# The second attention of a four-layer kernel: two heads' scores in 64-row tiles of TensorE

## The chip, the cores and the metric

The kernel runs on one core of a Trainium2 chip. The metric is the device time of one launch in microseconds. TensorE multiplies matrices into PSUM banks, VectorE (DVE), ScalarE (ACT) and GpSimd (POOL) work element by element, and SyncE (SP) issues most transfers. Each engine has its own in-order program, and they wait for one another on semaphores.

## The reference

Four blocks follow each other on x of 8 sequences x 512 tokens x 128 features, each with a residual and a layer norm: an attention with relative positions, a mixture of experts with two experts per token, a second attention, and a mixture of experts with fixed capacity. The change concerns the second attention (16 heads of 8 features; P, Z per query and head, j the position of the key):

```
mixed_q, mixed_k, mixed_v = x @ wq + bq, x @ wk + bk, x @ wv + bv
c = tanh(mixed_q @ wfq + bfq + (mean(mixed_q) @ wfg + bfg))
P, Z = sigmoid(sum(c * up)) * 512, sigmoid(sum(c * uz)) * 512
G = -(j - P)**2 * 2 / Z**2        
scores = q k^T / sqrt(8) + G;  probs = softmax(scores);  out = (probs v) @ wo + bo
```

## The kernel before

The function gauss_attention_phase computes the second attention, a sequence (a "batch") at a time. q and k are split into a high and a low half-precision part, and G, a polynomial in j, is folded into the same product: of every head the contraction has 32 rows, namely 3 x 8 rows of q parts against k parts and 8 rows of coefficients against constant key rows (the last of them carries the negated row maximum against ones). A group g is 4 heads. Before the change qop holds the 4 x 32 rows of a group on 128 partitions, and kop has for every head of the group a copy in which the rows of the other three heads are zero, so that each scores matmul contracts over all 128 rows.

Work is laid out in slots by schedule (L1113): a batch has 16 slots `at`, g = at // 4, s = at % 4, each in two halves. In a slot "head" is the scores of head s of group g (four matmuls a_s of 128 queries x 512 keys, L1287, two in each half, into the two banks s_ps; VectorE takes each one's row maximum, L1476, and its semaphore max_done frees the bank). "unit" is, six slots behind, the transposed scores of one block of 128 keys of a group: in each half two matmuls a_st (L1305) of two heads into st_ps[half], which ScalarE turns into exponentials (L1407); then, at the end of half 1, the value block of the block before (value, eight matmuls a_pv in 32-column tiles, L1318). The order on TensorE is written out in scores (L1290): S, a_st, a_st, S in each half. The first six slots of batch 0 have no unit; the closing "tail" has six slots with units and no heads.

Between the halves (table MIDDLE, slots 4, 8, 9, 10, 12) and after half 1 (table END, 13 of the 16 slots) one shared step uses the bank misc: preparation of the next batch (XT, Q, K, GB, F, PZ, CF, V), the transposes of the maxima (nm0 to nm3, L1341), the context results of the batch before (ctx0 to ctx3, L1327, CT, OUT). In slot 10 VectorE adds the residual and takes the statistics of the layer norm between its halves.

SP stores the parts into DRAM (spread, L1176; spread_coef, L1186: seven stores a batch) and loads them back as rows (gather, L1191: one DMA into qop and four into kop per group). minus_max (L1217) brings the negated maxima into qop; TensorE needs them two slots later. At the phase's start VectorE clears kop (L1428) ahead of its other setup steps, SP loads the constant key rows (L1172), and the first token step on VectorE (L1445) comes after all of its setup. The weights of this attention are loaded by SP during the first attention (L375) and split by GpSimd at the start of the second block (L1008).

The lines that set the order on TensorE (head_scores waits for max_done of bank c % 2, and the last line is followed by the unit's two a_st):

```
for c in range(2 * half, 2 * half + 2):
    if head:
        head_scores(*head, c)
    ...
    if c % 2 == 0:
        ...
```

## Time and profile before

| | |
|---|---|
| median of 3 runs | 1862.6 us (1861.72 to 1862.92) |
| profiled execution | 1862.57 us, of it the span 1860.8 us |
| TensorE matmuls busy | 1528.1 us, 82% of the span |
| VectorE busy | 1318.0 us, 71% |
| ScalarE busy | 930.7 us, 50% |
| GpSimd busy | 958.6 us, 52% |

All rows are of this profiled execution. A duration of a matmul contains the time in which the next one is already running, so busy time of TensorE is more than the time its order takes. PE is TensorE, PEld its loads of weights, SPq the queue in which SP issues DMAs. An arrow in brackets names what an engine's idle time waited for. PEclk is the granted clock of TensorE, 1.00 for 2.4 GHz and 0.50 for 1.2 GHz.

### The profile page before, as it was taken

What the parts mean: (1) busy time and instruction counts of PE and PEld (TensorE: products, weight loads), DVE (VectorE), ACT (ScalarE), POOL (GpSimd) and SP (SyncE); (2) the same over time, 40 slices, a digit from 0 to 9 for tenths busy, and PEclk for the clock granted to TensorE, in tenths of its full rate; (3) what the DMA queues carried; (4) which work ended last, traced back from release to release, by engine and by line L of the source; (5) the groups of instructions that cost most, each with busy time, mean ns of one, the idle gap of its engine ahead of it and who ended that gap; (6) DMA issues with size and microseconds to landing.
All of it is one profiled execution on the core that took longest, in us unless ns stands there. A gap on an engine that the chain in (4) does not pass through costs nothing. (4 is left out here: it accounts for less than half of the span.)

```text
span 1860.8 us, 37543 instructions
## 1 busy us (share of the span) xinstructions
PE 1528.1 (82%) x11749; PEld 863.8 (46%) x11749; DVE 1318.0 (71%) x3018; ACT 930.7 (50%) x1985; POOL 958.6 (52%) x1481
## 2 busy tenths in 40 slices
PE   5899989899898989999678888489989998996050
PEld 3566656565565656666446655123333333323050
DVE  4777777777777777777678888377777777784115
ACT  2555555555555555555324443166666666665010
POOL 3877777777787777777625555212111211100625
PEclk8999999999999999999779999599999999998575
DMA  5000000000000000000000000410101010100117
GB/s 166 7 0 2 0 0 0 0 0 0 0 0 0 0 0 0 0 0 0 1 1 1 0 0 0 133 31 28 37 20 35 27 36 22 35 11 16 29 32 73
DMA packets 38861, 34.53 MB, mean 19 GB/s; under 512 B 6124, under 2 KB 35042, under 8 KB 38690
## 3 DMA queue, kind: packets, MB, share of 16 engines
q1 hardware_dynamic: 34946, 28.07, 5.1%
q0 software_dynamic: 2048, 2.77, 1.7%
q10 hardware_dynamic: 1824, 3.15, 0.5%
q8 instruction: 23, 0.38, 0.1%
q14 instruction: 20, 0.16, 0.0%
HBM read 22.43 MB, written 12.85 MB: 19 GB/s over the span
## 5 line engine op out<-in xcount | busy, mean ns | idle before, releaser
L532 ACT ACTIVATE prob<-score_ps,nmax 128x512 f32<-128x512 f32 (+3 forms) x512 | 265.2, 528 | 285.5 <-DVE nmax L587 282.3
L1476 DVE TENSOR_REDUCE a_nm<-a_s 128x1 f16<-128x512 f32 x512 | 324.3, 687 | 59.5 <-PE a_s L1287 58.6
L1407 ACT ACTIVATE a_pt<-a_st 128x1024 f32<-128x1024 f32 x256 | 260.5, 1021 | 116.4 <-PE a_st L1305 112.8
L1287 PE MATMUL a_s<-a_kop,a_qop 128*128 128x512 f16 x512 | 198.6, 389 | 54.4 <-DVE a_nm L1476 37.2
L587 DVE TENSOR_REDUCE nmax<-score_ps 128x1 f32<-128x512 f32 (+3 forms) x512 | 221.1, 481 | 12.6 <-PE score_ps L438 6.8
L129 POOL TENSOR_TENSOR gate<-mhalf 128x1 f32<-128x1 f32 (+1 forms) x340 | 67.4, 198 | 285.0 <-ACT k L558 172.0
L451 PE MATMUL pt_ps<-ident,prob 128*128 128x128 f32 x1280 | 192.7, 282 | 21.5 <-DVE pt L610 17.7
L451 PEld LDWEIGHTS pt_ps<-ident,prob 128*128 128x128 f32 x1280 | 143.8, 143 | 76.4 <-DVE pt L610 49.2
L615 DVE SCALAR_TENSOR_TENSOR q<-proj_ps,q_bias,q_mult 128x512 f32<-128x512 f32 x130 | 97.5, 750 | 107.7 <-PE proj_ps L406 101.4
L688 POOL TENSOR_TENSOR q_l<-q,q_h 128x512 f16<-128x512 f32 x130 | 153.8, 1183 | 10.8
L688 POOL TENSOR_TENSOR k_l<-k,k_h 64x512 f16<-64x512 f32 x130 | 150.4, 1157 | 10.9
L435 PE MATMUL score_ps<-k_h,q_h 128*128 128x512 f16 (+3 forms) x512 | 154.5, 302 | 1.8 <-POOL q_l L688 0.2
L603 DVE TENSOR_SCALAR prob<-prob,rsum 128x128 f32<-128x128 f32 (+3 forms) x256 | 153.9, 661 | 2.3
L462 PE MATMUL pv_ps<-pt,v 128*64 128x512 f32 (+3 forms) x1024 | 154.1, 444 | 0.6 <-issue 0.6
L436 PE MATMUL score_ps<-k_l,q_h 128*128 128x512 f16 (+3 forms) x512 | 154.0, 301 | 0.0
L437 PE MATMUL score_ps<-k_h,q_l 128*128 128x512 f16 (+3 forms) x512 | 153.8, 300 | 0.0
L987 POOL TENSOR_TENSOR hid_l<-hid,hid_h 128x512 f16<-128x512 f32 x65 | 97.1, 1494 | 107.1 <-DVE hid_h L955 107.1
L1305 PE MATMUL a_st<-a_qop,a_kop 128*128 128x512 f16 x512 | 151.7, 379 | 0.2
L891 ACT ACTIVATE hid<-fps,b_cols 128x512 f32<-128x512 f32 x130 | 86.3, 687 | 127.3 <-PE fps L851 127.3
L1287 PEld LDWEIGHTS a_s<-a_kop,a_qop 128*128 128x128 f16 x512 | 50.6, 99 | 189.6 <-DVE a_nm L1476 155.4
L1318 PE MATMUL a_pv<-a_pt,a_vaug 128*32 128x512 f32 x1024 | 136.4, 604 | 0.7 <-ACT a_pt L1407 0.7
L715 POOL TENSOR_SCALAR prob<-prob,rsum 128x128 f32<-128x128 f32 (+3 forms) x256 | 131.0, 527 | 0.0
(344 smaller groups left out, 3537.8 us busy)
## 6 DMA issues: line engine op xcount, KB each, us to landing
a_qop<-q_parts SPq DMA_DIRECT2D x32, 128.0 KB
a_kop<-k_parts SPq DMA_DIRECT2D x128, 24.0 KB
x_tok<-in_L_attn_input_dram SPq DMA_DIRECT2D x4, 512.0 KB, 12.4
e_w<-in_L_ffn_w_dram SPq DMA_DIRECT2D x1, 2048.0 KB, 8.4
q_parts<-a_q_h SPq DMA_DIRECT2D x16, 128.0 KB
k_parts<-a_k_h SPq DMA_DIRECT2D x16, 128.0 KB
out_dram<-c_res SPq DMA_DIRECT2D x8, 256.0 KB
w_raw<-in_L_attn_qkv_dram ACTq DMA_DIRECT2D x1, 1536.0 KB, 7.0
```

Of the source, the lines that this page charges most:

```text
L435: nc.tensor.matmul(o, q_h[h][:, qs], m.k_h[h][:, 0:w], start=True, stop=False)
L436: nc.tensor.matmul(o, q_h[h][:, qs], m.k_l[h][:, 0:w], start=False, stop=False)
L437: nc.tensor.matmul(o, q_l[h][:, qs], m.k_h[h][:, 0:w], start=False, stop=False)
L451: mm = nc.tensor.transpose(pt_ps[at % 2][:, col + (c - j) * P:col + (c - j + 1) * P], prob[h][:, P_OFF[c] + j * P:P_OFF[c] + (j + 1) * P], ...
L462: mm = nc.tensor.matmul(pv_ps[64 * h:64 * h + 64, j * P:S], v32[:, j, 64 * h:64 * h + 64], pt[h][:, J_OFF[j]:J_OFF[j] + S - j * P], start= ...
L532: ins = nc.scalar.activation(prob[h][:, P_OFF[c]:P_OFF[c] + w], score_ps[u][:, col:col + w], ACT.Exp, bias=nmax[h][:, c:c + 1], accum_out= ...
L587: ins = nc.vector.tensor_reduce(nmax[h][:, c:c + 1], score_ps[u][:, col:col + P * (c + 1)], AX.X, ALU.max, negate=True)
L603: ins = nc.vector.tensor_scalar(pr, pr, rsum[h][:, c:c + 1], P_SCALE, ALU.mult, ALU.mult)
L688: return nc.gpsimd.tensor_tensor(lo, src, hi, ALU.subtract)
L1287: nc.tensor.matmul(s_ps[k][:, :], qop[:, g, c * P:(c + 1) * P], kop[:, hh, g, :], start=True, stop=True).then_inc(s_mm[k], 1)
L1407: nc.scalar.activation(pt[kc % 2][r][:, :, :], st_ps[r][:, :, :], ACT.Exp, scale=1.0 / SC).then_inc(exp_done[r], 1)
L1476: nc.vector.tensor_reduce(nm[g % 2][:, c, hh:hh + 1], s_ps[c % 2][:, :], AX.X, ALU.max, negate=True).then_inc(max_done[c % 2], 1)
```

## The change

A head's 32 rows get a 64-row tile of their own, with 32 rows of zeros below. qop and kop become [128, 2, 4, 512]: heads 0 and 1 of a group lie on partitions 0 and 64 of the first half, heads 2 and 3 on those of the second. A scores matmul contracts over 64 rows. In each half of a slot TensorE issues one scores matmul of two heads each, from rows 0 to 63 and 64 to 127, into the two banks, then the two a_st, also from the two row halves, and in half 1 the value block. A slot computes two query blocks of two heads instead of four of one. The counts of matmuls, maxima and exponentials stay. Features keep their natural order, so the rearranged loads and casts of the weights become plain ones (12 DMAs fewer). The constant key rows are stored once into DRAM and come with the gather. A group's gather takes four DMAs of 64 KB instead of one of 128 KB and four of 24 KB; the negated maxima take two DMAs instead of one. VectorE clears the zero rows of qop and kop with four memsets instead of clearing kop with one. Its core:

```diff
@@ -370,22 +370,17 @@
 
             loads = 0
 
-            def load(dst, src, scattered=False):
+            def load(dst, src):
                 nonlocal loads
-                sp.dma_start(dst, src, allow_slow_non_contiguous=scattered).then_inc(m.a_loaded, 16)
+                sp.dma_start(dst, src).then_inc(m.a_loaded, 16)
                 loads += 16
 
             for k, name in ((0, "wq"), (1, "wk"), (2, "wv"), (4, "wo")):
                 load(m.a_w[:, k, :], io[f"L1_attn_{name}"])
             for dst, name in ((m.a_w[:, 3, :], "wfq"), (m.a_wfg[:, :], "wfg")):
-                for g in range(4):
-                    load(dst[32 * g:32 * g + 32, :], io[f"L1_attn_{name}"].rearrange("(g h d) n -> g d h n", h=4, d=D1)[g])
-            for k, name in enumerate(("bq", "bk")):
-                for g in range(4):
-                    load(m.a_cols[32 * g:32 * g + 32, k:k + 1],
-                         io[f"L1_attn_{name}"].rearrange("(g h d a) -> g d h a", h=4, d=D1, a=1)[g], scattered=True)
-            for k, name in enumerate(("bfq", "bfg")):
-                load(m.a_cols[:, 2 + k:3 + k], io[f"L1_attn_{name}"].rearrange("(p a) -> p a", a=1))
+                load(dst[:, :], io[f"L1_attn_{name}"])
+            for k, name in enumerate(("bq", "bk", "bfq", "bfg")):
+                load(m.a_cols[:, k:k + 1], io[f"L1_attn_{name}"].rearrange("(p a) -> p a", a=1))
...
             for k in range(5):
-                raw, hi, lo = (t[:, k, :] for t in (m.a_w, m.a_w_h, m.a_w_l))
-                if k < 2:
-                    raw = raw.rearrange("p (g h d) -> p g d h", g=4, h=4)
-                    hi, lo = (t.rearrange("p (g d h) -> p g d h", g=4, h=4) for t in (hi, lo))
-                matrices.append((raw, hi, lo))
+                matrices.append(tuple(t[:, k, :] for t in (m.a_w, m.a_w_h, m.a_w_l)))
...
-        coef = sb("a_coef", [P, QC, G, 8, G], F16)
-        qop = sb("a_qop", [P, G, S], F16)
-        kop = sb("a_kop", [P, G, G, S], F16)
+        coef = sb("a_coef", [P, QC, G, G, 8], F16)
+        qop = sb("a_qop", [P, 2, G, S], F16)
+        kop = sb("a_kop", [P, 2, G, S], F16)
...
+        OP_LOADS = 4 * 16
+        NM_LOADS = 2 * 16
         PARTS = 7 * 16
-        q_dram = nc.dram_tensor("q_parts", (4, 32, G, S), F16).ap()
-        k_dram = nc.dram_tensor("k_parts", (3, 32, G, S), F16).ap()
+        q_dram = nc.dram_tensor("q_parts", (H1, 4, D1, S), F16).ap()
+        k_dram = nc.dram_tensor("k_parts", (H1, 4, D1, S), F16).ap()
...
+        head_rows = lambda hh: slice(64 * (hh % 2), 64 * (hh % 2) + 64)
...
@@ -1166,12 +1159,9 @@
                                  (m.e_w2[:, :, :, :], io["L1_ffn_w2"].rearrange("e (c p) d -> p e c d", p=P)),
                                  (m.e_wg[:, :], io["L1_ffn_gate_w"])):
                     sp.dma_start(dst, src).then_inc(m.e_loaded, 16)
-                sp.wait_ge(kzero, 1)
-                for hh in range(G):
-
-                    sp.dma_start(kop[96 + hh:P:G, hh, :, :],
-                                 io["c_key_rows"].unsqueeze(1).to_broadcast([8, G, S])).then_inc(kconst, 16)
-                sp.wait_ge(kconst, 16 * G)
+                sp.dma_start(k_dram[:, 3, :, :], io["c_key_rows"].unsqueeze(0).to_broadcast([H1, D1, S])).then_inc(kconst, 16)
+                sp.wait_ge(kconst, 16)
+                sp.wait_ge(op_zero, 2)
 
             def spread(nb):
 
@@ -1179,23 +1169,23 @@
                 for g in range(G):
                     sp.wait_ge(op_in[g], OP_LOADS * nb)
                 for n, src in ((0, q_h), (1, q_h), (2, q_l)):
-                    sp.dma_start(q_dram[n].rearrange("r g n -> g r n"), src[:, :]).then_inc(parts_out, 16)
+                    sp.dma_start(q_dram[:, n, :, :], src[:, :]).then_inc(parts_out, 16)
                 for n, src in ((0, k_h), (1, k_l), (2, k_h)):
-                    sp.dma_start(k_dram[n].rearrange("r g n -> g r n"), src[:, :]).then_inc(parts_out, 16)
+                    sp.dma_start(k_dram[:, n, :, :], src[:, :]).then_inc(parts_out, 16)
 
             def spread_coef(kind, b, nb):
                 sp.wait_ge(misc_out, use(kind, b, "CF") + 1)
-                sp.dma_start(q_dram[3].rearrange("r g n -> g r n"), coef_t[:, :]).then_inc(parts_out, 16)
+                sp.dma_start(q_dram[:, 3, :, :], coef_t[:, :]).then_inc(parts_out, 16)
                 sp.wait_ge(parts_out, PARTS * (nb + 1))
...
             def gather(nb, g):
                 if not (isinstance(nb, int) and nb == 0):
 
                     sp.wait_ge(st_mm[1], 16 * (nb - 1) + 4 * g + 4)
-                sp.dma_start(qop[:, g, :], q_dram[:, :, g, :].rearrange("t r n -> (t r) n")).then_inc(op_in[g], 16)
-                for hh in range(G):
-                    sp.dma_start(kop[hh:96:G, hh, g, :],
-                                 k_dram.rearrange("t (d h) g n -> (t d) h g n", h=G)[:, hh, g, :]).then_inc(op_in[g], 16)
+                for rows, parts in ((qop, q_dram), (kop, k_dram)):
+                    for j in range(2):
+                        sp.dma_start(rows[64 * j:64 * j + 32, :, g, :],
+                                     parts[G * g + j:G * g + G:2].rearrange("h t d n -> (t d) h n")).then_inc(op_in[g], 16)
...
             def minus_max(kind, b, _, g):
                 sp.wait_ge(misc_out, use(kind, b, f"nm{g}") + 1)
-                sp.dma_start(qop[P - G:P, g, :], nm_t[g % 2][:, :]).then_inc(nm_in[g], 16)
+                for t in range(2):
+                    sp.dma_start(qop[31:P:64, t, g, :], nm_t[g % 2][2 * t:2 * t + 2, :]).then_inc(nm_in[g], 16)
...
@@ -1275,36 +1266,35 @@
                 shared(kind, b, "CF")
                 for c in range(QC):
                     mm = nc.tensor.transpose(misc16[:, c * P:(c + 1) * P],
-                                             coef[:, c, :, :, :].rearrange("p g t h -> p (g t h)"), ident16[:, :])
+                                             coef[:, c, :, :, :].rearrange("p g h t -> p (g h t)"), ident16[:, :])
                 mm.then_inc(misc_mm, 1)
 
-            def head_scores(b, g, hh, c):
-
-                if hh == 0 and c == 0:
+            def head_scores(b, g, s, half):
+
+                if s == 0 and half == 0:
                     pe.wait_ge(op_in[g], OP_LOADS * (b + 1))
-                k = c % 2
-                pe.wait_ge(max_done[k], 2 * (16 * b + 4 * g + hh) + c // 2)
-                nc.tensor.matmul(s_ps[k][:, :], qop[:, g, c * P:(c + 1) * P], kop[:, hh, g, :], start=True,
-                                 stop=True).then_inc(s_mm[k], 1)
+                c = 2 * (s % 2) + half
+                for k in range(2):
+                    r, t = head_rows(k), s // 2
+                    pe.wait_ge(max_done[k], 2 * (16 * b + 4 * g + s) + half)
+                    nc.tensor.matmul(s_ps[k][:, :], qop[r, t, g, c * P:(c + 1) * P], kop[r, t, g, :], start=True,
+                                     stop=True).then_inc(s_mm[k], 1)
 
             def scores(half, head, unit):
 
 
-                for c in range(2 * half, 2 * half + 2):
-                    if head:
-                        head_scores(*head, c)
-                    if not unit:
-                        continue
+                if head:
+                    head_scores(*head, half)
+                if unit:
                     b, g, kc, first = unit
-                    if c == 0 and kc == 0:
-                        pe.wait_ge(nm_in[g], 16 * (b + 1))
-                    if c % 2 == 0:
-                        r = c // 2
-                        pe.wait_ge(exp_done[r], 16 * b + 4 * g + kc)
-                        for i in range(2):
-                            mm = nc.tensor.matmul(st_ps[r][:, i, :], kop[:, 2 * r + i, g, kc * P:(kc + 1) * P], qop[:, g, :],
-                                                  start=True, stop=True)
-                        mm.then_inc(st_mm[r], 1)
+                    if half == 0 and kc == 0:
+                        pe.wait_ge(nm_in[g], NM_LOADS * (b + 1))
+                    pe.wait_ge(exp_done[half], 16 * b + 4 * g + kc)
+                    for i in range(2):
+                        r = head_rows(i)
+                        mm = nc.tensor.matmul(st_ps[half][:, i, :], kop[r, half, g, kc * P:(kc + 1) * P], qop[r, half, g, :],
+                                              start=True, stop=True)
+                    mm.then_inc(st_mm[half], 1)
                 if unit and half and not first:
                     value(*((b, g, kc - 1) if kc else (b, g - 1, QC - 1) if g else (b - 1, G - 1, QC - 1)))
 
...
@@ -1425,8 +1415,11 @@
         def _(dve):
             def setup():
                 steps = Steps(dve, ln_dve)
-                nc.vector.memset(kop[:, :, :, :].rearrange("p a b n -> p (a b n)"), 0.0).then_inc(kzero, 1)
-                nc.vector.memset(coef[:, :, :, :, :].rearrange("p c g t h -> p (c g t h)"), 0.0)
+                for rows in (qop, kop):
+                    for j in range(2):
+                        zero = nc.vector.memset(rows[64 * j + 32:64 * j + 64, :, :, :].rearrange("p a b n -> p (a b n)"), 0.0)
+                    zero.then_inc(op_zero, 1)
+                nc.vector.memset(coef[:, :, :, :, :].rearrange("p c g h t -> p (c g h t)"), 0.0)
...
@@ -1466,15 +1459,17 @@
             def maxima(half, head, unit):
                 if not head:
                     return
-                b, g, hh = head
-                n = 16 * b + 4 * g + hh
-                if hh == 0 and half == 0:
-
-                    dve.wait_ge(nm_in[(g + 2) % G], 16 * (b + 1) if g >= 2 else 16 * b)
-                for c in range(2 * half, 2 * half + 2):
-                    dve.wait_ge(s_mm[c % 2], 2 * n + c // 2 + 1)
-                    nc.vector.tensor_reduce(nm[g % 2][:, c, hh:hh + 1], s_ps[c % 2][:, :], AX.X, ALU.max,
-                                            negate=True).then_inc(max_done[c % 2], 1)
+                b, g, s = head
+                n = 16 * b + 4 * g + s
+                if s == 0 and half == 0:
+
+                    dve.wait_ge(nm_in[(g + 2) % G], NM_LOADS * (b + 1) if g >= 2 else NM_LOADS * b)
+                c = 2 * (s % 2) + half
+                for k in range(2):
+                    hh = 2 * (s // 2) + k
+                    dve.wait_ge(s_mm[k], 2 * n + half + 1)
+                    nc.vector.tensor_reduce(nm[g % 2][:, c, hh:hh + 1], s_ps[k][:, :], AX.X, ALU.max,
+                                            negate=True).then_inc(max_done[k], 1)
...
                 pool.wait_ge(cent_done, nb + 1)
                 for (x, y_, total, slots) in ((z, z, ca, (0, 1)), (ca[:, :, :], c, cb, (3,)), (cb[:, :, :], c, cc, (5,))):
                     for n in slots:
-                        nc.gpsimd.tensor_tensor(coef[:, :, :, n, :], by_group(x), by_group(y_), ALU.mult)
+                        nc.gpsimd.tensor_tensor(coef[:, :, :, :, n], by_group(x), by_group(y_), ALU.mult)
                     steps.step(nc.gpsimd.tensor_tensor(total[:, :, :], x, y_, ALU.mult))
                 for hi, lo, t in ((0, 2, ca), (3, 4, cb), (5, 6, cc)):
-                    last = nc.gpsimd.tensor_tensor(coef[:, :, :, lo, :], by_group(t[:, :, :]), coef[:, :, :, hi, :], ALU.subtract)
+                    last = nc.gpsimd.tensor_tensor(coef[:, :, :, :, lo], by_group(t[:, :, :]), coef[:, :, :, :, hi], ALU.subtract)
                 last.then_inc(coef_done, 1)
```

## Rows read from the trace of the kernel before

**Rows 1.** The page's first part: busy us (share) xinstructions per engine.
```profile
PE 1528.1 (82%) x11749; PEld 863.8 (46%) x11749; DVE 1318.0 (71%) x3018; ACT 930.7 (50%) x1985; POOL 958.6 (52%) x1481
```

**Rows 2.** Groups by line, 1100-1760 us: count; busy, mean; idle before.
```profile
L1476 DVE TENSOR_REDUCE a_nm<-a_s 128x1 f16<-128x512 f32 x512 | 324.3, 687 | 59.5 <-PE a_s L1287 58.6
...
L1287 PE MATMUL a_s<-a_kop,a_qop 128*128 128x512 f16 x512 | 198.6, 389 | 54.4 <-DVE a_nm L1476 37.2 <-DMA a_kop<-k_parts 9.9 <-issue 1.0
L1305 PE MATMUL a_st<-a_qop,a_kop 128*128 128x512 f16 x512 | 151.7, 379 | 0.2
L1318 PE MATMUL a_pv<-a_pt,a_vaug 128*32 128x512 f32 x1024 | 136.4, 604 | 0.7 <-ACT a_pt L1407 0.7
```

**Rows 3.** Timeline of one slot, TensorE and VectorE: start us, us, instruction.
```profile
1388.24 0.38 PE L1287 MATMUL a_s<-a_kop,a_qop 128*128 128x512 f16 x1
...
1388.65 2.54 DVE L1476 TENSOR_REDUCE a_nm<-a_s 128x1 f16<-128x512 f32 x4 [1.27 <-PE a_s L1287]
...
1388.89 0.91 PE L1287 MATMUL a_s<-a_kop,a_qop 128*128 128x512 f16 x2
...
1390.07 0.38 PE L1287 MATMUL a_s<-a_kop,a_qop 128*128 128x512 f16 x1
...
1390.37 1.06 PE L1318 MATMUL a_pv<-a_pt,a_vaug 128*32 128x512 f32 x8
...
1391.37 0.39 PE L1287 MATMUL a_s<-a_kop,a_qop 128*128 128x512 f16 x1
```

**Rows 4.** Timeline of slot 13, where VectorE first uses a context result.
```profile
1427.54 2.51 DVE L1476 TENSOR_REDUCE a_nm<-a_s 128x1 f16<-128x512 f32 x4
...
1428.28 0.39 PE L1287 MATMUL a_s<-a_kop,a_qop 128*128 128x512 f16 x1 [0.41 <-DVE a_nm L1476]
...
1429.25 1.07 PE L1318 MATMUL a_pv<-a_pt,a_vaug 128*32 128x512 f32 x8
```

**Rows 5.** Timeline of slot 4, begun at 1391.37: its value block.
```profile
1393.62 1.06 PE L1318 MATMUL a_pv<-a_pt,a_vaug 128*32 128x512 f32 x8
```

**Rows 6.** Timeline: first scores matmul of slot 11, after slot 10.
```profile
1419.72 0.39 PE L1287 MATMUL a_s<-a_kop,a_qop 128*128 128x512 f16 x1 [1.06 <-DVE a_nm L1476]
```

**Rows 7.** Timeline of TensorE, second block: 32-row matmuls, then a full one.
```profile
953.86 0.63 PE L841 MATMUL fps<-b_l,comb_t_h 32*128 32x512 f16 x1
954.29 0.63 PE L842 MATMUL fps<-b_h,comb_t_l 32*128 32x512 f16 x1
954.85 0.61 PE L849 MATMUL fps<-xt_h,w_h 128*128 128x512 f16 x1
```

**Rows 8.** Timeline of the phase's start: VectorE, SP's queue, TensorE.
```profile
1163.94 3.47 DVE L1428 MEMSET a_kop<- 128x4096 uint32 x1 [1.20 <-PEq L736]
...
1168.46 0.69 DVE L1445 TENSOR_TENSOR a_xt_l<-a_misc,a_xt_h 128x512 f16<-128x512 f32 x1
...
1185.06 0.51 SPq L1188 DMA_DIRECT2D q_parts<-a_coef_t  x1
1191.54 0.34 SPq L1195 DMA_DIRECT2D a_qop<-q_parts  x1
...
1196.47 1.04 PE L1287 MATMUL a_s<-a_kop,a_qop 128*128 128x512 f16 x2 [9.92 <-DMA a_kop<-k_parts]
```

**Rows 9.** Windows: length, TensorE busy (count), PEclk, DMA share, GB/s.
```profile
950.00:952.00 2.00, 2.00 (x6) 0.50 0.00 0
1188.00:1190.00 2.00, 0.00 (x0) 0.50 0.27 96
1208.00:1210.00 2.00, 1.15 (x4) 0.81 0.00 0
1212.00:1214.00 2.00, 1.30 (x4) 1.00 0.01 2
```

**Rows 10.** Timeline of ScalarE in the tail.
```profile
1683.93 3.90 ACT L1407 ACTIVATE a_pt<-a_st 128x1024 f32<-128x1024 f32 x4 [0.51 <-PE a_st L1305]
```

**Rows 11.** Timeline of SP's queue in slot 4: the negated maxima.
```profile
1393.74 0.61 SPq L1219 DMA_DIRECT2D a_qop<-a_nm_t  x1
```

More of the change, by code:

```diff
@@ L1070, in gauss_attention_phase @@
         names = lambda *a: [sem("a_" + n) for n in a]
-        setup_done, kzero, kconst, vset = names("setup_done", "kzero", "kconst", "vset")
+        setup_done, op_zero, kconst, vset = names("setup_done", "op_zero", "kconst", "vset")
         misc_mm, misc_out = names("misc_mm", "misc_out")
@@ L1079, in gauss_attention_phase @@
         nm_in = [sem(f"a_nm_in{g}") for g in range(G)]
-        OP_LOADS = (1 + G) * 16
+        OP_LOADS = 4 * 16
+        NM_LOADS = 2 * 16
         PARTS = 7 * 16
-        q_dram = nc.dram_tensor("q_parts", (4, 32, G, S), F16).ap()
-        k_dram = nc.dram_tensor("k_parts", (3, 32, G, S), F16).ap()
+        q_dram = nc.dram_tensor("q_parts", (H1, 4, D1, S), F16).ap()
+        k_dram = nc.dram_tensor("k_parts", (H1, 4, D1, S), F16).ap()
         PREP = ["XT", "Q", "K", "GB", "F", "PZ", "CF", "V"]
@@ L1218, in minus_max @@
                 sp.wait_ge(misc_out, use(kind, b, f"nm{g}") + 1)
-                sp.dma_start(qop[P - G:P, g, :], nm_t[g % 2][:, :]).then_inc(nm_in[g], 16)
+                for t in range(2):
+                    sp.dma_start(qop[31:P:64, t, g, :], nm_t[g % 2][2 * t:2 * t + 2, :]).then_inc(nm_in[g], 16)
             schedule(sp, {"setup": setup, "prepared": prepared, "slot": slot, "nm": minus_max})
             for g in range(G):
-                sp.wait_ge(nm_in[g], 16 * B)
+                sp.wait_ge(nm_in[g], NM_LOADS * B)
             sp.wait_ge(m.e_loaded, 48)
@@ L1414, in maxima @@
             def maxima(kind, b, _, g):
-                act.wait_ge(nm_in[(g + 2) % G], 16 * (b + 1) if g >= 2 else 16 * b)
+                act.wait_ge(nm_in[(g + 2) % G], NM_LOADS * (b + 1) if g >= 2 else NM_LOADS * b)
                 used(kind, b, f"nm{g}")
```

## The prediction

> **What bounds the kernel now.** I read the page's first part, then the groups by line of the second attention, then the order of time inside single slots, where the answer lies. The page puts TensorE at 82% of the span and VectorE at 71% [rows 1]. The change touches the second attention only, from the first scores matmul at 1196.47 us [rows 8] to the tail around 1684 [rows 10]: 8 batches of 16 slots, and six slots and closing steps more. By lines, its costliest groups are 512 row maxima on VectorE at 687 ns, 512 scores matmuls (a_s, L1287) at 389 ns, 512 transposed scores (a_st, L1305) at 379 ns, and the value matmuls (a_pv, L1318) [rows 2]. Summed like this TensorE looks full. It is not: durations of matmuls overlap. In a slot the first scores matmul starts at 1388.24 and the second at 1388.89 with two a_st between them, so one 512-column matmul costs (0.65)/3 = 0.22 us of TensorE's order, not 0.38 [rows 3].
>
> Inside that slot I call S0 the start of the first scores matmul (1388.24), D0 the start of VectorE's four maxima (1388.65) and V the start of the value block (1390.37). There are only two banks a_s, so the third scores matmul S2 needs the first maximum and the fourth S3 the second. The pair of rows "1388.89 x2, 0.91 long" ends at 1389.80, and less one duration of 0.38 S2 began at 1389.42: 0.77 after D0, against 0.22 if TensorE's columns had set it. A maximum comes every 2.54/4 = 0.63 us. S3 comes at 1390.07, V 0.30 later, and V plus 1.00 is the next S0 [rows 3]. So the period of a slot is S0, D0 (+0.41), V (D0 + 1.72), + 1.00 for the value block, + the shared matmul of the slot. In the slot where a context result delays VectorE it is the same: S2 at D0 + 0.74, V at D0 + 1.71 [rows 4]. The hinge is that S2 and its two a_st run in the time of the second maximum: S2, a_st, a_st, S3 take 0.65 and the maximum 0.63, and both end together.
>
> **The change part by part.** The sum is made against the profiled run, 1862.57 us (span 1860.8), practically the median of 1862.6.
>
> *Order in a half slot.* Before: S, a_st, a_st, S. After: both scores matmuls (one 64-row tile each, banks 0 and 1), then both a_st as a pair, then in half 1 the value block. In half 1 the first tile waits for the first maximum and starts at about D0 + 0.75 as now; the second waits for the second maximum, D0 + 0.75 + 0.63 = D0 + 1.38. TensorE is in order, so the a_st pair, which needed nothing, is now queued behind that wait, and the value block behind the pair. If the pair runs side by side: V = D0 + 1.38 + 0.22 + 0.31 = D0 + 1.91, against D0 + 1.72 [rows 3, 4]. Cost 0.19 us, on the path. The columns saved (four of eight issues, 0.86 us) fall where TensorE waited anyway.
>
> Per batch of 16 slots, by where each slot's half 1 starts: 12 slots are paced by VectorE as in [rows 3, 4]: 12 x 0.19 = 2.28. Three slots (4, 8, 12) have the transposes of the maxima between the halves: V is S0 + 2.25 there [rows 5], after the change 0.41 + 1.91 = 2.32, so 3 x 0.07 = 0.21. In slot 10 the next S0 waits 1.06 us for VectorE [rows 6], so nothing is lost.
>
> *Changes of tile shape.* S and a_st now have another shape than the shared matmuls. Nothing here shows 64-row tiles; the nearest is the end of a run of 32-row matmuls, where the next full one starts 0.56 us on instead of 0.43 [rows 7]: 0.13. A bound from below is 0. One from above is 0.14: a matmul's duration exceeds its issue by 0.389 - 0.22 = 0.17, so the value matmuls' 604 ns are 0.43 of issue, four abreast twice are 0.86, and the block takes 1.00 with its change of shape [rows 2, 3]. I take 0.13. Changes around a shared matmul between the halves lie in the time of the first maximum. Of the 13 slots that end in a shared matmul, in 6 VectorE or ScalarE must first use its result, which hides it; 7 pay: 0.91. The Trainium skill, "TensorEngine Tiling (Array Packing)", Key Properties, says that changing the tiling mode drains the engine; this row agrees in sign, and the rule speaks against the change.
>
> *Do two tiles run side by side?* The value block does it with 32-column tiles: 8 matmuls of mean 604 ns lie in 1.06 us [rows 2, 3]. For row tiles I take the same. The Trainium skill, "TensorE: Matmul & The Clock Gate", Part 3, gives about 4 ns from one tile's start to the next's in another row group; by it the pair costs 0.22, as I took.
>
> So 2.28 + 0.21 + 0.91 = 3.4 us a batch. Batch 0 has scored units in 10 of its slots, the others in all 16: 122/16 = 7.6 batches, 25.9 us.
>
> *Start.* VectorE's clearing grows from one memset of 4096 words (3.47 us) to four of 2048 words (6.9), and the first token step waits behind it at 1168.46; so the coefficients come 3.5 us later: their store, issued at 1185.06, moves to 1188.6. It is covered: the gather starts only at 1191.54, as the seven stores of 128 KB drain at 96 GB/s with a DMA share of 0.27 [rows 8, 9]. In the other order (cover gone) it costs 3.5. A group's gather has four DMAs instead of five, about 0.7 us less ahead of the first scores at 1196.47. I take 0, bounds -1 and +3.5. The Trainium skill, "DMA: Bandwidth & Descriptors", How many engines (k), lets the outermost size set the number of engines: 4 before, 16 after. The 0.27 agrees; by it the stores drain sooner, which makes the cover for later coefficients thinner and gains nothing.
>
> *Clock at the start.* It is low until about 1209 [rows 9]; with half-height tiles spread between waits it may stay low until value blocks start. A slot with a value block costs some 1.5 us more at half clock (the block alone 0.86). I take +2, bounds 0 and +6.
>
> *Tail.* Six slots without scores, where ScalarE runs four exponentials in 3.90 us without a gap [rows 10]. TensorE's pairs save at most 0.43 a slot, 2.6; I take -1, bounds 0 and -2.6.
>
> *At nothing:* the second DMA of the negated maxima costs SP one more issue of 0.61 us [rows 11]. Behind it in SP's queue stand the gathers and the spreading. The reader is the a_st at the start of the second slot on, more than one whole slot (3.1 us) later. If that cover went, TensorE would wait 0.6 us in four slots a batch. The fewer loads are issued by SP early in the first attention, and first waited for when it has ended. The plain instead of the rearranged casts on GpSimd are not on its critical work. Counts of maxima, exponentials and value matmuls stay.
>
> Sum: 25.9 + 0 + 2 - 1 = 26.9, so 1889.5 us. Its own range: without the shape term and with tiles 0.04 quicker, 12 x 0.15 x 7.6 = 13.7, so 1876; with 0.06 more between the tiles and the upper bounds at the start, 1901.
>
> **The rivals.** (a) *The tiles run one after the other.* The pair then costs another 0.22 on the path in all 122 slots: +27, 1916. For it: no row shows row tiles, and the 32-row matmuls before 954.29 follow each other at 0.43 [rows 7], but those all use the same rows of the array. Against it: the value block.
>
> (b) *Faster: TensorE's own order is the bound.* The page's 82% and the 389 ns mean [rows 1, 2] read like that. The place is S0 to V. If S2 waited for no maximum, the pairs would save 4 x 0.22 = 0.86 less 0.13: 122 x 0.73 = 89 us, 1774. It decides where TensorE reaches S2 later than D0 + 0.77. Only [rows 5] comes near (V 0.12 later than S0 + 0.41 + 1.72); a saving in three or four slots of that sort would give 1855 at most. The Trainium skill's Tiling page, Theoretical Speedup, promises up to 2x for contractions of 64 and less; that is this rival. Its Performance Considerations, PSUM Bottleneck, warn that reading PSUM then binds, which is what [rows 3] show already now.
>
> (c) *The clock falls.* Now it is 1.00 even where single scores matmuls stand 0.6 us apart (1212 to 1214), but it stayed at 0.50 under 32-row matmuls without a gap (950 to 952) [rows 9]. So 64-row tiles with waits between them may go either way. One or two slots a batch at half clock add 1.75 each: some 8 x 2 x 1.75 = 28, 1917; the whole stage, 122 x 1.75 = 214, 2103.
>
> (d) *No net effect:* a 64-row tile is over sooner than a 128-row one, a few hundredths twice on the path, and shape changes are free: 1862 to 1866. No row bears it out.
>
> **How the numbers follow.** Forecast 0.59, (a) 0.12, (c) 0.10 partly and 0.03 wholly, (b) 0.09, (d) 0.07. The predicted time is the forecast's. The range takes in (d), (a) and the partial (c): 1860 to 1920, which leaves out (b) and the full (c), 0.12, and a little beyond. This kernel's runs can tell about 0.2% (3.7 us) from no change: faster 0.09, same 0.07, slower 0.84.
>
> **What would show it.** In the changed trace: in half 1 the two scores tiles start 0.6 us apart, in half 0 together; a_st pair starts and ends within 0.3 us; V at D0 + 1.9; slots like [rows 3] last 3.3 instead of 3.1 us; TensorE's busy share falls, VectorE's total stays, and the idle time before a_s by the maxima grows. The a_st at 0.22 apart shows (a); V before D0 + 1.72 shows (b); PEclk below 1.00 after 1230 us shows (c). I am wrong if the second scores tile in half 1 does not wait for the second maximum, or if the value block is not the next thing behind it.

## The result and the profile after

The changed kernel takes 1893.51 us (median of 4 runs, 1889.76 to 1896.15) against 1862.16 us of the kernel before beside it: ratio 1.0164, 95% interval 1.0151 to 1.0178, some 31 us slower. The profiled execution took 1895.43 us, of it the span 1893.7 us.

First the page's busy times and the groups of the second attention (count; busy us, mean ns; idle before them), which answer to [rows 1, 2].

```profile
PE 1503.4 (79%) x11749; PEld 825.6 (44%) x11749; DVE 1317.8 (70%) x3021; ACT 931.0 (49%) x1985; POOL 959.1 (51%) x1481
...
L1471 DVE TENSOR_REDUCE a_nm<-a_s 128x1 f16<-128x512 f32 x512 | 319.7, 685 | 83.0 <-PE a_s L1280 81.5
...
L1280 PE MATMUL a_s<-a_kop,a_qop 64*128 64x512 f16 x512 | 161.6, 410 | 104.6 <-DVE a_nm L1471 99.3 <-DMA a_kop<-k_parts 4.1 <-issue 0.8
```

VectorE's work is the same, TensorE is busy 24.7 us less, and what it no longer does has become idle time: TensorE's idle before a_s for the maxima went from 37.2 to 99.3 us, and VectorE waits for the scores 81.5 instead of 58.6 us. Less work on TensorE, more time: that speaks for the order and not for the columns, which the experiments below test.

One slot, TensorE and VectorE (start us, us, instruction), against [rows 3]:

```profile
1387.60 0.39 PE L1280 MATMUL a_s<-a_kop,a_qop 64*128 64x512 f16 x2
...
1387.83 0.38 PE L1295 MATMUL a_st<-a_qop,a_kop 64*128 64x512 f16 x2
1388.03 2.49 DVE L1471 TENSOR_REDUCE a_nm<-a_s 128x1 f16<-128x512 f32 x4 [0.82 <-PE a_s L1280]
...
1388.78 0.39 PE L1280 MATMUL a_s<-a_kop,a_qop 64*128 64x512 f16 x1 [0.57 <-DVE a_nm L1471]
...
1389.37 0.39 PE L1280 MATMUL a_s<-a_kop,a_qop 64*128 64x512 f16 x1 [0.21 <-DVE a_nm L1471]
1389.38 0.60 PE L1295 MATMUL a_st<-a_qop,a_kop 64*128 64x512 f16 x2
...
1389.91 1.06 PE L1308 MATMUL a_pv<-a_pt,a_vaug 128*32 128x512 f32 x8
```

In half 0 two tiles start together (x2, 0.39 us long together) and the a_st pair 0.23 us later: they run side by side. In half 1 the second scores tile waits for the second maximum and starts 0.59 us after the first; the a_st, which wait for nothing of their own (in half 0 they follow the scores at once), start with it and not before, and the value block stands behind them at D0 + 1.88 (1388.03 to 1389.91). Before it was D0 + 1.72.

For the length of a batch I use a mark that comes once in each: GpSimd's first step of the layer norm. Before, then after, the first and the last of the seven that are a batch apart or nearly so:

```profile
1294.47 0.20 POOL L135 TENSOR_TENSOR a_ve<-a_mv,ln_eps 128x4 f32<-128x4 f32 x1
1356.82 0.20 POOL L135 TENSOR_TENSOR a_ve<-a_mv,ln_eps 128x4 f32<-128x4 f32 x1
...
1663.25 0.20 POOL L135 TENSOR_TENSOR a_ve<-a_mv,ln_eps 128x4 f32<-128x4 f32 x1 [13.97 <-DVE a_mv L114]
```

```profile
1304.47 0.21 POOL L135 TENSOR_TENSOR a_ve<-a_mv,ln_eps 128x4 f32<-128x4 f32 x1
1370.21 0.19 POOL L135 TENSOR_TENSOR a_ve<-a_mv,ln_eps 128x4 f32<-128x4 f32 x1
1437.51 0.20 POOL L135 TENSOR_TENSOR a_ve<-a_mv,ln_eps 128x4 f32<-128x4 f32 x1
...
1697.22 0.20 POOL L135 TENSOR_TENSOR a_ve<-a_mv,ln_eps 128x4 f32<-128x4 f32 x1 [14.41 <-DVE a_mv L114]
```

A batch took 62.3 us. Now one takes 65.7, the next 67.3; over the six intervals it is 392.75 against 368.78 us, 24.0 more. From the end of the second block (I take the start of VectorE's last step in it, x_tok<-x_tok,f_mv,f_rstd: 1161.63 us before, 1161.38 us after) to the first mark it is 143.09 against 132.84, 10.2 more; from the last of these marks to the tail's own (1738.43 and 1703.84) 41.2 against 40.6.

Why the batches are uneven is seen in windows (length; busy and count of PE, PEld, DVE, ACT, POOL; PEclk; DMA share, GB/s) and in TensorE's timeline in the first of the falls among them:

```profile
1360.00:1380.00 20.00, 16.97 (x116) 5.60 (x108) 14.99 (x38) 11.11 (x14) 4.16 (x12) 0.91 0.00 0
1380.00:1400.00 20.00, 15.21 (x108) 4.21 (x104) 13.82 (x25) 12.31 (x15) 0.91 (x2) 1.00 0.16 42
1400.00:1420.00 20.00, 15.70 (x90) 3.40 (x90) 13.52 (x23) 12.45 (x15) 5.50 (x8) 0.91 0.06 17
...
1401.37 0.39 PE L1280 MATMUL a_s<-a_kop,a_qop 64*128 64x512 f16 x1 [1.48 <-DVE a_nm L1471]
...
1403.71 0.61 PE L1236 MATMUL a_misc<-a_xt_h,a_w_h 128*128 128x512 f16 x1
...
1405.11 0.61 PE L1280 MATMUL a_s<-a_kop,a_qop 64*128 64x512 f16 x2
```

0.91 over 20 us is a fall to 1.2 GHz (matmuls take 0.61 instead of 0.39); from 1400 to 1410 us PEclk is 0.83, so this one lasted 3.4 us. Before, PEclk stayed at 1.00 from about 1209 us into the tail, 1700 us. Now it is 0.50 until about 1226 us, and then falls ten times, once or twice in all batches but one (1236, 1270, 1308, 1372, 1403, 1441, 1506, 1536, 1639, 1700 us): all but the first in slot 11, two or three microseconds after the mark above, or in slot 2, the one behind XT. What TensorE did before it: in slot 2 it had waited 1.48 us for VectorE, its longest wait there, and in slot 11 three times (0.90, 0.21, 0.21), before every scores tile but one. The same waits brought no fall in the batch from 1572 to 1636 us (0.90 at 1572.31, 1.48 at 1601.45): what decides between them stays open.

### The profile page after: what moved, and what is told of

Same layout as the page of the kernel before. It is cut to its first block and busy times, and to the rows that moved or that the text cites. A ratio compares the mean times of both kernels' runs of the same rounds, so it can differ in the third digit from the quotient of the medians.

```text
span 1893.7 us, 37537 instructions
## 1 busy us (share of the span) xinstructions
PE 1503.4 (79%) x11749; PEld 825.6 (44%) x11749; DVE 1317.8 (70%) x3021; ACT 931.0 (49%) x1985; POOL 959.1 (51%) x1481
## 3 DMA queue, kind: packets, MB, share of 16 engines
q0 software_dynamic: 2048, 2.77, 1.6%
## 5 line engine op out<-in xcount | busy, mean ns | idle before, releaser
L1471 DVE TENSOR_REDUCE a_nm<-a_s 128x1 f16<-128x512 f32 x512 | 319.7, 685 | 83.0 <-PE a_s L1280 81.5
L1280 PE MATMUL a_s<-a_kop,a_qop 64*128 64x512 f16 x512 | 161.6, 410 | 104.6 <-DVE a_nm L1471 99.3
L1280 PEld LDWEIGHTS a_s<-a_kop,a_qop 64*128 64x128 f16 x512 | 37.2, 93 | 252.7 <-DVE a_nm L1471 202.0
L1308 PE MATMUL a_pv<-a_pt,a_vaug 128*32 128x512 f32 x1024 | 144.1, 636 | 1.1 <-ACT a_pt L1397 0.9
L1521 POOL TENSOR_TENSOR a_vaug<-a_v,a_bv 128x128 f32<-128x128 f32 x32 | 14.4, 453 | 234.9 <-PE a_pv L1308 139.3
```

Of the source, the lines that this page charges most:

```text
L1280: nc.tensor.matmul(s_ps[k][:, :], qop[r, t, g, c * P:(c + 1) * P], kop[r, t, g, :], start=True, stop=True).then_inc(s_mm[k], 1)
L1471: nc.vector.tensor_reduce(nm[g % 2][:, c, hh:hh + 1], s_ps[k][:, :], AX.X, ALU.max, negate=True).then_inc(max_done[k], 1)
```

## The experiments

Each is the changed or the previous kernel with a small edit. In the pieces of code, + is added and - taken out.

**The order alone, taken back.** The 64-row tiles stay; the a_st pair moves between the two scores tiles.

```
                 if head:
-                    head_scores(*head, half)
+                    head_scores(*head, half, 0)
                 if unit:
...
                     mm.then_inc(st_mm[half], 1)
+                if head:
+                    head_scores(*head, half, 1)
```

> The changed kernel with the order of the kernel before inside a half slot: first scores tile, the a_st pair, second scores tile. Everything else as changed. Theory A (the pair and the value block are queued behind the second tile's wait for the second maximum): the value block starts 0.2 us earlier against the start of the maxima (about 1.7 instead of 1.9), 122 times, so about 1870, and nearer 1865 if the clock then falls less often. Rival B (the loss is in the shapes, the clock and the transfers, not in the order): 1888 to 1894.

1862.27 us, ratio 1.000 (0.999 to 1.001): all 31 us are gone, somewhat more than expected.

```profile
1391.46 2.49 DVE L1472 TENSOR_REDUCE a_nm<-a_s 128x1 f16<-128x512 f32 x4 [1.35 <-PE a_s L1279]
...
1392.22 0.39 PE L1279 MATMUL a_s<-a_kop,a_qop 64*128 64x512 f16 x1 [0.57 <-DVE a_nm L1472]
1392.22 0.59 PE L1294 MATMUL a_st<-a_qop,a_kop 64*128 64x512 f16 x2
1392.81 0.39 PE L1279 MATMUL a_s<-a_kop,a_qop 64*128 64x512 f16 x1
1393.13 1.06 PE L1309 MATMUL a_pv<-a_pt,a_vaug 128*32 128x512 f32 x8
```

The value block is at D0 + 1.67. The marks of the layer norm stand 61.7 us apart (1298.30 to 1360.01), 0.65 less than before: 12 slots by the 0.05 us that V gained. That is all that the halved columns bring in this order. The start takes it back: to the first mark it is 138.4 us against 132.8, with the clock low for 17 us longer, as in the changed kernel, and two falls (1234 and 1265 us).

**The order alone, put into the kernel before,** with its 128-row matmuls: both scores matmuls of a half, then both a_st.

> The kernel before with only the new order inside a half slot: both scores matmuls, then both a_st, all of 128 rows. Theory A: the value block now comes two a_st later, 0.40 us a slot in 119 to 122 slots, about 1910, and the granted clock stays 1.00. Rival B: 1862 to 1866.

1903.38 us, ratio 1.0222 (1.0205 to 1.0239): slower than with 64-row tiles, and with the clock at 1.00 from 1208 us into the tail.

```profile
1388.64 2.49 DVE L1477 TENSOR_REDUCE a_nm<-a_s 128x1 f16<-128x512 f32 x4 [1.24 <-PE a_s L1287]
...
1389.99 0.39 PE L1287 MATMUL a_s<-a_kop,a_qop 128*128 128x512 f16 x1 [0.21 <-DVE a_nm L1477]
1390.22 0.59 PE L1306 MATMUL a_st<-a_qop,a_kop 128*128 128x512 f16 x2
1390.74 1.06 PE L1319 MATMUL a_pv<-a_pt,a_vaug 128*32 128x512 f32 x8
```

V is at D0 + 2.10, 0.38 later than before, and a batch takes 67.3 us (1300.44, 1367.78). So the order costs 5.0 us a batch by itself; the pair side by side gives 0.22 of the 0.38 back in each slot. The order costs time whatever the tile, by the wait in front of the pair.

**Cover against the clock.** In the changed kernel the a_st pair of half 0 is issued three times in slots s = 1, 2, 3, where TensorE waits anyway; the repeats compute the same results.

```
-                    for i in range(2):
+                    repeats = 1 if half or not head or head[2] == 0 else 3
+                    for i in [0, 1] * repeats:
```

> The changed kernel, in which the a_st pair of half 0 is issued three times instead of once in the slots with s = 1, 2, 3, in the time in which TensorE waits for the first maximum; the results are the same. Theory C (of the loss, 10 to 13 us are ten falls of the clock to 0.50 of some 3.5 us each): no fall after the clock has risen once, 1880 to 1884, and less spread between runs. Rival (the falls cost nothing, since VectorE paces the slots): 1892 to 1896.

1882.34 us, ratio 1.0105 (1.0089 to 1.0122), against 1.0164 of the changed kernel: more work, 11.2 us less time. The windows that read 0.91 above:

```profile
1360.00:1380.00 20.00, 16.83 (x131) 6.33 (x129) 17.08 (x41) 10.99 (x14) 4.61 (x13) 1.00 0.11 32
1380.00:1400.00 20.00, 16.57 (x113) 4.57 (x114) 13.53 (x24) 13.55 (x18) 1.66 (x4) 1.00 0.05 14
...
1300.93 0.20 POOL L135 TENSOR_TENSOR a_ve<-a_mv,ln_eps 128x4 f32<-128x4 f32 x1
1365.66 0.20 POOL L135 TENSOR_TENSOR a_ve<-a_mv,ln_eps 128x4 f32<-128x4 f32 x1
```

No fall is left in the stage until its tail, and each full batch takes 64.7 us. That is the price of order and shape without the clock: 64.7 - 62.3 = 2.4 us a batch. One interval of the changed kernel without a fall has the same length (1571.80 to 1636.51); the other full ones are 1.0 us longer for one fall, 2.6 for two, 3.9 where one of the two was of 6.8 us. Over the six intervals the clock makes 392.75 - 383.67 = 9.1 us. The gain in the whole, 11.2 us, has a part from the start too, where the clock rose sooner (it was low for 58.0 instead of 64.9 us).

Beside it the first experiment's batch of 61.7 us shows what the order alone is worth: 3.0 us a batch, an estimate of 23 us over 7.6 batches. The rest of its 31 us is in falls that do not come: three before the tail instead of ten.

**The value block behind half 0,** in the changed kernel's order, in all slots.

> The changed kernel with the value block after half 0 instead of after half 1. Theory A carried on (what stands between the second maximum and the next slot is the cost, and TensorE has 0.5 to 0.7 us free before the first maximum of a slot is done): the value block lies beside two maxima, and a slot comes near VectorE's own time, about 2.9 us instead of 3.3: about 1845, at most 1860. Rival: the value block waits there for the exponentials of the slot before, and half 1 comes later by as much as is gained: 1885 to 1900.

1867.67 us, ratio 1.0032 (1.002 to 1.0045): 26 us faster than the changed kernel, but 23 us slower than expected and 8 beyond the outer end. A full batch takes 60.8 to 62.0 us, though slots 2, 5 and 6 last 3.1 us in it, against 3.8, 3.8 and 3.4 before. Three things take time back, of which the timeline shows the first two; none of them was tested by itself:

```profile
1377.81 0.38 PE L1331 MATMUL a_misc<-a_ident,a_nm 128*4 128x128 f16 x4 [1.34 <-DVE a_nm L1471]
...
1389.73 1.07 PE L1308 MATMUL a_pv<-a_pt,a_vaug 128*32 128x512 f32 x8 [0.31 <-ACT a_pvs L1402]
```

The transposes nm3 stand at the end of slot 15, where the value block had covered the wait for the last maxima; that is open now, 1.34 us. In s = 3 the value block waits for the cast of a_pvs. And the clock falls once or twice a batch (1292, 1299, 1353, 1360 us and so on); the batches with one fall are the ones of 60.8. The expectation looked at the plain slot only.

**The same with the better order, and without those slots.** The first experiment's order; the value block behind half 0 except in s = 3 and in slot 10, where it stays.

```
-                if unit and half and not first:
+                if unit and half == value_half(unit[1], unit[2]) and not first:
+            def value_half(g, kc):
+                return int(kc == 1 or (g, kc) == (1, 0))
```

> The changed kernel in the order of e1_order (scores tile, a_st pair, scores tile in both halves), with the value block behind half 0 instead of half 1 except in slots 3, 7, 11, 15 (where it waits for the cast of a_pvs, and where the maxima's transposes and OUT stand) and in slot 10 (where VectorE takes the statistics). e4_value_half0 with the block in half 0 in all slots had plain slots of 2.9 to 3.2 us but came to 1867.7 us: its trace shows nm3 waiting 1.3 us for the last maxima of slot 15, the value block of s = 3 waiting for a_pvs, and 62.7 us of half clock. Theory: those three took back what the shorter slots gave; two are gone here, so 1845 to 1860 us, with falls of the clock left. Rival: the slot with the value block between the halves is no shorter once the clock is counted, because TensorE's order of one slot is the bound: 1862 to 1870.

1825.39 us, ratio 0.9797 (0.9781 to 0.9813): 37 us less than with the first experiment's order alone, and 20 below the low end of what was expected.

```profile
1292.16 0.21 POOL L135 TENSOR_TENSOR a_ve<-a_mv,ln_eps 128x4 f32<-128x4 f32 x1
1347.73 0.21 POOL L135 TENSOR_TENSOR a_ve<-a_mv,ln_eps 128x4 f32<-128x4 f32 x1
...
1360.12 1.07 PE L1312 MATMUL a_pv<-a_pt,a_vaug 128*32 128x512 f32 x8
1360.26 4.96 DVE L1475 TENSOR_REDUCE a_nm<-a_s 128x1 f16<-128x512 f32 x8
1361.12 0.39 PE L1279 MATMUL a_s<-a_kop,a_qop 64*128 64x512 f16 x1
```

A batch takes 55.6 us, against 62.3 before; two of the five full ones take 57.1, and in each of these the clock fell once. The 1.0 us of the value block now lies where TensorE waited for the first maximum: VectorE runs through two slots (x8) without a gap. Only now is there a use for the columns that the tiles save.

**The kernel before with its value block so moved,** 128-row matmuls, nothing else.

> The kernel before (128-row tiles), with its value block behind half 0 in the same slots as in e6_mixed, and nothing else. Tells whether what e6_mixed gains belongs to the 64-row tiles or to the place of the value block. TensorE's work of a plain slot is 4 scores and 4 a_st matmuls of 0.22 us and the value block of 1.0 us, 2.8 us in all against slots of 3.13 us; with 64-row tiles the first is 0.8 us less in each slot. Theory: the place of the value block helps both, here by less as TensorE has less room: 1848 to 1862 us, with no fall of the clock, as TensorE is busy nearly throughout. Rival: TensorE is the bound once the block stands between the halves and VectorE waits for the third scores tile: 1870 to 1900.

1843.22 us, ratio 0.9895 (0.9878 to 0.9911); marks at 1290.54 and 1349.36 us, 58.8 us a batch.

```profile
1389.80 0.39 PE L1287 MATMUL a_s<-a_kop,a_qop 128*128 128x512 f16 x1
...
1390.22 1.34 DVE L1479 TENSOR_REDUCE a_nm<-a_s 128x1 f16<-128x512 f32 x2 [0.63 <-PE a_s L1287]
```

Here TensorE starts its matmuls one behind the other and VectorE waits for the scores; from 1350 to 1400 us TensorE is busy 48.4 of 50 us, against 46.4 in the kernel with the tiles. Both kernels have the order S, a_st, a_st, S, so in the batches the tiles, with the loads that feed them, are what parts the two. Of the 6.8 us that a batch got shorter in the experiment above, 3.5 belong to the place of the value block alone and 3.3 to the 64-row tiles on top of it. The tiles are worth 18 us where TensorE's order is the bound, which it was not before.

**Order and repeats together,** two kernels: the first experiment's order in half 1, the a_st pair of half 0 three times or twice.

> The changed kernel with two edits at once. In half 1 the a_st pair stands between the two scores tiles, as in e1_order; in half 0 the a_st pair is issued three times in the slots s = 1, 2, 3, as in e3_repeats (the repeats compute the same results). Theory: the two causes are separate, the in-order wait of the second scores tile (e1_order took it away and fell to 1862.3 us with 34.9 us of half clock left in its trace) and the clock that falls while TensorE waits (e3_repeats held it and gained 11 us). Then both together give 1862.3 less most of what the remaining falls cost: 1850 to 1858 us, faster than the kernel before by 0.2 to 0.6%, and no fall of the granted clock between the start and the tail. Rival: the gain of e1_order is itself one of the clock (its order gives TensorE less idle time in one piece), so that the two don't add: 1862 or more. A second rival: the repeats in half 0, now without slack behind them, come onto the path: 1865 to 1880.

> As e5_order_repeats (in half 1 the a_st pair between the two scores tiles), but with the a_st pair of half 0 issued twice instead of three times in the slots s = 1, 2, 3. e5 had no fall of the clock between 1238 and 1701 us and yet took 1864.7 us. Theory: its third pair was too much: the repeats end 1.05 us after the slot's first scores tile, and the first scores tile of half 1 comes 0.1 us after the maximum that releases it, which over some 11 slots and 8 batches takes back the 9 us that the clock gives. One pair less ends 0.4 us sooner and is clear of it: 1853 to 1859 us. Rival: the clock is worth next to nothing once the order of e1_order stands (its falls lie where TensorE waits for VectorE anyway): 1861 to 1864.

With three: 1864.69 us, ratio 1.0008 (0.9998 to 1.0017). With two: 1858.95 us, ratio 0.9986 (0.9977 to 0.9995). Both have no fall between 1238 and 1696 us. The theory of the first (1850 to 1858) fell. A batch takes 61.9 us with three pairs (1298.39 to 1360.33) and 61.7 with two (1296.04 to 1357.72), as it does without repeats where no fall comes: the third pair does come onto the path, as the second rival had it, with 0.26 us a batch. The 3.3 us that two pairs gain over none are all there at the first mark, 135.1 against 138.4 us from the end of the second block (1160.98 and 1159.91 us). By the first maxima of the slots 2.4 of them are there at slot 8 of the first batch: the clock had risen at 1218.4 instead of 1224.1 us. The fall at 1265 us made one slot last 5.11 us (1262.91 to 1268.02) where with two pairs it lasts 3.83 (1261.97 to 1265.80). The one at 1610 us cost 0.9. So a fall costs about a microsecond in this order too; there are only few. The number of the second theory (1853 to 1859) came, at its slow end. The reason that it gave, the third pair on the path, holds, but is worth less than its 9 us; the rest of the 5.7 us between the two is not attributed.

**The memsets.** In the changed kernel, then in the one of 1825.4 us, the clearing of the zero rows is moved on VectorE behind the first token step; in the second of them that of qop alone, and that of kop behind the gate bias. SP's wait for them moves to just before the first gathers.

```
                     nc.vector.tensor_tensor(lo[:, :], misc[:, :], hi[:, :], ALU.subtract).then_inc(misc_out, 1)
+                    if kind == "prep0":
+                        zeros()
```

> The changed kernel with the four memsets of the zero rows moved on VectorE from the start of the phase to behind the first xt_l, and SyncE's wait for them moved to just before the first gathers. Theory: the memsets delayed xt_l by 4.4 us and through it all of the phase's start (1172.88 us against 1168.46 us before); behind xt_l they are hidden by the stores of the parts, so the phase starts some 4 us earlier and the kernel takes 1888.5 to 1890.5 us. Rival: something else in the start is late next (the DMAs of the parts, the low clock at the start): a gain under 1 us, 1892.5 or more.

> e6_mixed (1825.4 us) with the memsets of the zero rows moved on VectorE: the two of a_qop behind the first xt_l, the two of a_kop behind the first gate bias, SyncE's wait for them just before the first gathers. In e8_memset_late all four stood behind xt_l and ended at 1178.34, right ahead of the gate bias at 1178.38: what is due next was late by them, and the start gained 2.6 us instead of 4.4 us. Theory: two by two each fits into an idle stretch of VectorE (6.0 us behind xt_l, 4.75 us behind the gate bias), and the start gains 4.4 us: 1820.5 to 1822.5 us. Rival: the stores and gathers of the operands or the low clock of the start hold the first scores as before: 1823 to 1825.5.

The first gives 1891.67 us (1890.37 to 1895.77; ratio 1.0151, 1.0134 to 1.0168), a gain of 1.8 us, between the theory's number and the rival's, and not parted from nothing: the interval overlaps that of the changed kernel. Its trace has the first maximum 2.7 us sooner after the end of the second block, and takes part of that back in the fall at 1235 us, which lasted 10.2 instead of 3.4 us. The second gives 1813.67 us, ratio 0.974 (0.9726 to 0.9754), 11.7 us less than without, more than twice the expectation. VectorE in it:

```profile
1167.98 1.76 DVE L1436 MEMSET a_qop<- 32x2048 uint32 x1 [0.48 <-issue]
...
1172.90 0.16 DVE L1455 SCALAR_TENSOR_TENSOR a_gbias<-a_misc,a_bf 128x1 f32<-128x1 f32 x1 [0.92 <-PE a_misc L1255]
1173.54 1.76 DVE L1436 MEMSET a_kop<- 32x2048 uint32 x1 [0.48 <-issue]
```

The start is 6.2 us shorter and not 4.4, because the kernel before had a memset ahead of the first token step too; nothing waits for them now. And the clock rises 13.6 us sooner after the end of the second block (1212.1 against 1227.4 us, the two profiles being 1.6 us apart there): to the first mark it is 7.2 us less in all. Another 2.9 lie between the first mark and the seventh (331.7 against 334.6 us), where one interval instead of three is 1.5 us longer for a fall. The rest of the 11.7 is not attributed. This kernel beats both, by 2.6% and 4.2%.

## Why the prediction was right, and where only its sum was

The forecast of 1889.5 us stands 4.0 us from the median, inside its own range of 1876 to 1901. The direction and the mechanism were right; that the number is so close is partly luck, as two of its terms were off by more than that, in opposite directions. By its steps:

*What bounds the kernel.* Right. VectorE's maxima set the pace and S2 and V hang on them: taking TensorE's columns away left a_nm at 685 ns and made TensorE idle. Rival (b), TensorE's order as the bound, fell with the first slot; it became true only after the value block had been moved (1825 us with the tiles, 1843 without).

*The order in a half slot.* Right in mechanism and nearly in size. V went to D0 + 1.88, not 1.91; so 12 x 0.16 = 1.9 us a batch and not 2.3. The order by itself was tested both ways, out of the changed kernel and into the one before.

*The slots with nm.* As forecast in kind: V at S0 + 2.30 (1408.63 to 1410.93) against 2.25 of [rows 5], 0.05 for 0.07.

*Changes of shape.* 0.10 us in place of 0.13: from the last matmul of a shared step to the next scores tile 0.32 us (1424.10 to 1424.42) where it was 0.22. From 7 slots that is 0.7 us.

These three make 1.9 + 0.15 + 0.7 = 2.8 us a batch; the stage shows 2.4. Over 7.6 batches that is 18.2 us where 25.9 had been put down: too large by 7.7, a mis-sized term. The 0.4 between 2.8 and 2.4 shows when a batch of the kernel before is set beside one with the repeats, slot by slot from first maximum to first maximum: slots 2, 5, 6 and 7 are 0.24 to 0.27 us longer, eight others 0.14 to 0.18, slots 4 and 8 0.05, slot 10 nothing, and slot 15 is 0.05 shorter. So the change of shape is paid in four slots and not in seven.

*Side by side.* Right: 0.39 us for two tiles. Rival (a) fell.

*Start.* The memsets took what was said and more: four of 1.76 us with 0.47 between them, 8.5 us from the first one's start to the last one's end, and the first token step 4.4 us later instead of 3.5. The cover held, though, for another reason than the one given.

```profile
1189.71 0.52 SPq L1178 DMA_DIRECT2D q_parts<-a_coef_t  x1
1191.95 0.82 SPq L1187 DMA_DIRECT2D a_qop<-q_parts  x2
...
1183.00:1185.00 2.00, 0.40 (x2) 0.26 (x2) 0.97 (x3) 0.28 (x1) 0.01 (x1) 0.50 0.69 200
1187.00:1189.00 2.00, 0.61 (x4) 0.34 (x4) 0.00 (x0) 0.00 (x0) 1.24 (x5) 0.50 0.00 0
```

The last two lines are windows of the changed kernel (their last numbers are DMA share and GB/s). The gather comes 2.2 us after the store of the coefficients, and came 6.5 us after it [rows 8]: the stores move 200 GB/s at a DMA share of 0.69, where it was 96 at 0.27 [rows 9], and have drained before the coefficients are made. The first scores start at 1195.31 us, 1.2 earlier than before. I had put it down as a thinner cover that gains nothing; it was what let the start absorb 4.4 us. The Trainium skill, "DMA: Bandwidth & Descriptors", How many engines (k), would have 4 engines before and 16 after by the outermost size. The trace agrees in kind: the share went from 0.27 to 0.69, and a store of 128 KB takes 2.3 us.

*Clock.* The term was +2 for the start and rival (c), at 0.10, for falls in the stage. Both happened: the start cost more than was put down, and the falls were not in the sum at all. Up to the first maximum of slot 8 of the first batch (1226.32 against 1221.79 us) the changed kernel loses 4.8 us, counted from the end of the second block, although its first scores came earlier; the low clock lasted 17 us longer. The first experiment, which has the old order, loses 4.2 us up to there (1224.23 us), so nearly all of it is the start and not the order. From there to the same point of the last batch, seven batches on, it is 430.5 us in the kernel before (1221.79 to 1652.28), 447.2 with the repeats (1225.26 to 1672.48) and 459.7 in the changed one (1226.32 to 1685.97): 16.7 for order and shapes, again 2.4 a batch, and 12.4 for the falls. Rival (c) had the place, one or two slots a batch, and too high a price: 1.75 us a slot was a slot at half clock with nothing hidden, and a fall of 3.4 us cost about 1.0 to 1.5, since VectorE goes on at its own pace meanwhile.

So in the two profiled executions 4.8 + 16.7 + 12.4, less 0.8 behind that slot, make 33.1 us; the medians are 31.4 apart. The forecast's 26.9 had 7.7 us too much for order and shapes, nearly 3 too little for the start and some 12 missing for the falls. Its sum was right to 4 us; its terms were not.

*Tail.* -1 as forecast by one measure: from the last long run of exponentials to the cast of ct_h 16.26 us (1717.07 to 1733.33) against 17.25 (1681.50 to 1698.75). From the last of the full marks to the tail's own it is 0.6 us more, with the fall at 1700 us and slots of the last batch in it.

*At nothing.* No wait for the negated maxima's second DMA shows in the groups, and those for the first loads neither.

## What to carry to other kernels

Where a stage is paced by another engine, work taken off TensorE can be worth next to nothing until its order is changed so that the free time has a use (0.65 us a batch here); and an in-order engine pays for a wait with all that is queued behind it, so an instruction that waits belongs behind those that don't. Ask of each matmul what stands next and needs nothing: here the same two matmuls before instead of behind a waiting tile were worth 31 us, the falls of the clock that went with them included, and the value block moved into the gap another 37 us. A sum that comes out right proves none of its terms; the length of one undisturbed batch parted order from clock at once.

## What the hardware showed that I had not expected

- Less work for TensorE came with a slower clock: its busy time in the changed stage fell and PEclk went from a steady 1.00 to ten falls, nine of 3.4 us and one of 6.8. Repeating two matmuls, which nobody needs, gained 11.2 us.
- A value block that takes 1.06 us at 2.4 GHz showed 1.28 to 1.65 us where a fall began in it (at 1402.50, 1440.34 and 1307.30 us), and 1.93 us where the clock was low all through it (1373.47 us).
- Tiles in different row halves follow each other more loosely than the order of issue. With the order S, a_st, a_st, S an a_st starts within 0.01 us of the scores tile ahead of it (1392.22), and the other 0.2 us later. It is the one in the other half of the rows, issued last of the three: in the trace's records the one at 1392.22 carries the pair's semaphore increment, which the kernel puts on the second of the two. But a tile whose semaphore is not there holds back even a tile of the idle half (1389.37 and 1389.38).
- A memset of 2048 words took 1.76 us on 32 partitions where one of 4096 words on 128 took 3.47 us [rows 8]: by these two shapes the time goes by words in a partition and not by partitions, so four on quarters of the partitions take 7.0 us by their own rows, twice one on all, and 8.5 us with the time between them.
